# Front of an attention and expert kernel: identity made on GpSimd, both tiles of x transposed first, group 0's queries projected whole

### What does this kernel compute?

```python
# per sequence: x 256 x 128, context 256 x 128, 16 heads of 8
h = layernorm(x)
q, k, v = proj(h, wq, bq), proj(ctx, wk, bk), proj(ctx, wv, bv)
scores = where(mask == 0, -inf, q @ k.T / sqrt(8))
x = x + (softmax(scores) @ v) @ wo.T + bo
h = layernorm(x)
# 4 experts, top 2 of them by router_w, hidden width 2730
y = (silu(h @ gate_w + gate_b) * (h @ up_w + up_b)) @ down_w + down_b
out = x + sum over experts of (y * routing weight)
```

### Which lines change?

GpSimd writes the identity with an affine select, and the load of the constants leaves those 128 columns out. TensorE transposes both tiles of x into two banks before the first projection. Group 0's queries are projected, rounded and packed whole and second; before, the second tile of them went through late steps of its own. Two packs move between the halves of unit 0's tops, the sixth projection moves ahead of the values, and its rounding moves behind the first half of unit 0's exponentials. Two of twenty filler matmuls at the start go, and the two in the gaps.

```diff
-PROJ = [(1, 0), (1, 1), (0, 0), (0, 1), (1, 2), (0, 2), (1, 3), (0, 3)]
-FRONT_WARM, GAP_WARM, EARLY_WARM, TAIL_WARM = 20, 1, 2, 8
+PROJ = [(1, 0), (0, 0), (1, 1), (0, 1), (1, 2), (0, 2), (1, 3), (0, 3)]
+FRONT_WARM, EARLY_WARM, TAIL_WARM = 18, 2, 8
...
-        ident = cst[:, C_ID:C_ID + P]
+        ident = sb("ident", [P, P])[:, :]
...
-            sp.dma_start(cst[:, :], consts).then_inc(s_cst, 16)
+            sp.dma_start(cst[:, C_LO:C_ALL], consts[:, C_LO:C_ALL]).then_inc(s_cst, 16)
...
             pool.memset(one[:, :], 1.0).then_inc(s_pset, 1)
+            pool.wait_ge(s_pset, 2)
+            pool.affine_select(ident, one[:, :].to_broadcast([P, P]), pattern=[[1, P]], compare_op=ALU.is_equal,
+                               fill=0.0, base=0, channel_multiplier=-1).then_inc(s_ident, 1)
...
-            pool.wait_ge(s_late_pack, 1)
...
-            for n, g in PROJ[0:6]:
+            for n, g in PROJ[0:5]:
                 low_rows(n, g)
...
                     ins.then_inc(s_exp, 1)
+                    if (u, half) == (0, 0):
+                        low_rows(*PROJ[5])
...
-                    low_rows_late()
...
+            for t in range(QT):
+                copy_xnT(t)
             dve.wait_ge(s_cst, 16)
-            copy_xnT(0)
-            pack(*PROJ[0])
-            copy_xnT(1)
-            for n, g in PROJ[1:3]:
+            for n, g in PROJ[0:2]:
                 pack(n, g)
...
                 by_head(dve, 0, j, j + 2, 0).then_inc(s_qhd, 1)
-            pack(*PROJ[3])
...
+                    if u == 0 and half == 0:
+                        for n, g in PROJ[2:4]:
+                            pack(n, g)
...
-                if u == 1:
-                    pack_late()
...
             keep_warm(FRONT_WARM, warm_bank)
+            pe.wait_ge(s_ident, 1)
+            for t in range(QT):
+                transpose_xn(t)
             pe.wait_ge(s_wqk, 1)
             pe.wait_ge(s_ctx, 16)
             project(*PROJ[0])
-            pe.wait_ge(s_cst, 16)
-            transpose_xn(0)
-            project(*PROJ[1])
-            keep_warm(GAP_WARM, idle_bank)
-            pe.wait_ge(s_xnT, 1)
-            transpose_xn(1)
             pe.wait_ge(s_wqk, 2)
-            project(*PROJ[2])
-            keep_warm(GAP_WARM, idle_bank)
-            pe.wait_ge(s_xnT, 2)
-            project(*PROJ[3])
-
+            pe.wait_ge(s_xnT, QT)
+            for n, g in PROJ[1:4]:
+                project(n, g)
             pe.wait_ge(s_pack, packed(1, 0))
-            pe.matmul(late_bank, wqk[:, 0, 0, :, :].rearrange("p q c -> p (q c)"), xnT[:, P:S],
-                      start=True, stop=True).then_inc(s_late, 1)
             project(*PROJ[4])
...
                 if u == 0:
+                    project(*PROJ[5])
                     project_values()
                     pe.wait_ge(s_pack, packed(1, 1))
-                    for n, g in PROJ[5:8]:
+                    for n, g in PROJ[6:8]:
                         project(n, g)
```

More of the change, by code:

```diff
@@ L126, in program @@
         ovb, misc = [bank[6], bank[7]], bank[7]
-        xnT_bank, v_bank, warm_bank, idle_bank = bank[4], bank[3], bank[4], bank[1]
-        late_bank = bank[6][:, S:S + P]
+        xnT_bank, v_bank, warm_bank = [bank[4], bank[1]], bank[3], bank[4]
         inverse_bank, value_bank = bank[3], [bank[4], bank[0]]
@@ L150, in program @@
         s_raw = [sem(f"wraw_loaded{r}") for r in range(RAW_RING)]
-        s_pset, s_third = sem("pool_constants_made"), sem("epsilon_tuples_made")
+        s_pset, s_third, s_ident = sem("pool_constants_made"), sem("epsilon_tuples_made"), sem("identity_made")
         s_stat, s_var, s_rstd, s_xn = sem("stats_made"), sem("variance_made"), sem("rstd_made"), sem("xn_made")
@@ L155, in program @@
         s_qkhi, s_pack = sem("qk_low_rows_rounded"), sem("qk_packed")
-        s_late, s_late_lo, s_late_pack = sem("late_projected"), sem("late_low_rows_rounded"), sem("late_packed")
         s_warm, s_rspread = sem("warm_set"), sem("last_inverses_repeated")
@@ L192, in packed @@
             return PROJ.index((n, g)) + 1
-        def width(n, g):
-            return P if (n, g) == (0, 0) else S
         def by_head(engine, g, j0, j1, qt):
@@ L330, in low_rows @@
                 act.wait_ge(s_proj, packed(n, g) if g < G - 1 else len(PROJ))
-                w = width(n, g)
-                act.activation(qkhi[:, g, n, 0:w], proj_bank[n, g][:, 0:w], ACT.Identity, bias=bqk_sb[:, 1, n, g:g + 1],
+                act.activation(qkhi[:, g, n, :], proj_bank[n, g], ACT.Identity, bias=bqk_sb[:, 1, n, g:g + 1],
                                scale=cst[:, C_LO + n:C_LO + n + 1]).then_inc(s_qkhi, 1)
[L335 to L340, removed]
-            for n, g in PROJ[0:6]:
+            for n, g in PROJ[0:5]:
                 low_rows(n, g)
@@ L469, in pack @@
                 dve.wait_ge(s_qkhi, packed(n, g) if g < G - 1 else len(PROJ))
-                w = width(n, g)
-                dve.scalar_tensor_tensor(out=qkpack[:, g, n, 0:w], in0=proj_bank[n, g][:, 0:w],
-                                         scalar=bqk_sb[:, 0, n, g:g + 1], in1=qkhi[:, g, n, 0:w].bitcast(F32),
+                dve.scalar_tensor_tensor(out=qkpack[:, g, n, :], in0=proj_bank[n, g],
+                                         scalar=bqk_sb[:, 0, n, g:g + 1], in1=qkhi[:, g, n, :].bitcast(F32),
                                          op0=ALU.add, op1=ALU.subtract).then_inc(s_pack, 1)
[L475 to L480, removed]
             def copy_xnT(t):
                 dve.wait_ge(s_tx, t + 1)
-                dve.tensor_copy(xnT[:, t * P:(t + 1) * P], xnT_bank[:, t * P:(t + 1) * P]).then_inc(s_xnT, 1)
+                dve.tensor_copy(xnT[:, t * P:(t + 1) * P], xnT_bank[t][:, 0:P]).then_inc(s_xnT, 1)
             def make_values():
@@ L718, in project @@
             def project(n, g):
-                moving, w = ctx_sb if n else xnT, width(n, g)
-                pe.matmul(proj_bank[n, g][:, 0:w], wqk[:, n, g, :, :].rearrange("p q c -> p (q c)"), moving[:, 0:w],
+                moving = ctx_sb if n else xnT
+                pe.matmul(proj_bank[n, g], wqk[:, n, g, :, :].rearrange("p q c -> p (q c)"), moving[:, :],
                           start=True, stop=True).then_inc(s_proj, 1)
@@ L724, in transpose_xn @@
                 pe.wait_ge(s_xn, t + 1)
-                pe.transpose(xnT_bank[:, t * P:(t + 1) * P], xn[:, t, :], ident).then_inc(s_tx, 1)
+                pe.transpose(xnT_bank[t][:, 0:P], xn[:, t, :], ident).then_inc(s_tx, 1)
             def keep_warm(count, dst):
@@ L797, in weigh_values @@
                     pe.wait_ge(s_pack, len(PROJ))
-                    pe.wait_ge(s_late_pack, 1)
                     pe.wait_ge(s_vaug, 1)
```

### Where does the old version spend its time?

One profiled execution on the slowest core, in us unless ns is written; L12 is line 12 of the kernel. 1 busy time (PEld: TensorE's weight loads), 2 busy tenths in 40 slices (PEclk: granted clock), 3 DMA queues, 4 the chain that ended last, 5 costly groups with the idle time before them and its releaser, 6 DMA issues.

```text
span 138.8 us, 3196 instructions; the slowest of 8 cores (135.1 to 138.8 us)
## 1 busy us (share of the span) xinstructions
PE 132.4 (95%) x1089; PEld 125.0 (90%) x1089; DVE 99.9 (72%) x273; ACT 116.0 (84%) x250; POOL 99.7 (72%) x79
## 2 busy tenths in 40 slices
PE   7997899999999999999999999999999999999990
PEld 5575687776999999999999999999999999999990
DVE  0599999976378976858666786677657677765692
ACT  4559999967799988999989799989888999897650
POOL 4466999963199997788988687978685898877100
PEclk9999999999999888899988888888888998888998
DMA  4639930433017687644799654556566465100001
GB/s 78 163 51 303 324 124 0 120 115 112 0 28 194 197 213 165 205 131 139 206 234 282 204 167 154 146 176 164 175 159 186 131 212 159 54 0 0 5 0 38
DMA packets 8800, 19.14 MB, mean 138 GB/s; under 512 B 1224, under 2 KB 3024, under 8 KB 8784
## 3 DMA queue, kind: packets, MB, share of 16 engines
q1 hardware_dynamic: 8784, 18.94, 48.1%
HBM read 18.80 MB, written 0.14 MB: 136 GB/s over the span
## 4 chain that ended last, share of the span: by engine, by line
PE 86%; DVE 7%; DMA 2%; POOL 1%; issue 1%; SPq 1%; ACT 0%; DVEq 0%; ACTq 0%
PE bank L904 16%; PE bank L907 16%; PE bank L905 16%; PE bank L931 8%; PE bank L924 8%; PE bank L925 8%; PE bank L786 5%; PE bank L802 3%; PE bank L774 2%; DMA ctx_sb<-in_ctxT 2%; DVE qkpack L471 2%; DVE bank L524 2%; POOL qhead L201 1%; DVE qhead L201 1%; PE bank L720 0%
## 5 line engine op out<-in xcount | busy, mean ns | idle before, releaser
L294 POOL TENSOR_TENSOR wlo<-wraw,whi 128x768 fp32r<-128x768 f32 (+1 forms) x44 | 80.7, 1835 | 19.8 <-ACT whi L432 18.9
L670 DVE SCALAR_TENSOR_TENSOR bank<-bank,wbias,gact 128x256 f32<-128x256 f32 x84 | 37.3, 488 | 28.3 <-ACT gact L410 28.1
L904 PE MATMUL bank<-xhi,whi 128*128 128x256 f32 x172 | 51.3, 298 | 0.0
L907 PE MATMUL bank<-xlo,whi 128*128 128x256 f32 x172 | 51.2, 298 | 0.0
L905 PE MATMUL bank<-xhi,wlo 128*128 128x256 f32 x172 | 51.1, 297 | 0.0
L410 ACT ACTIVATE gact<-bank,wbias 128x256 f32<-128x256 f32 x88 | 37.2, 478 | 10.5 <-PE bank L907 10.1
L904 PEld LDWEIGHTS bank<-xhi,whi 128*128 128x128 f32 x172 | 36.1, 210 | 0.1
L907 PEld LDWEIGHTS bank<-xlo,whi 128*128 128x128 f32 x172 | 36.1, 210 | 0.0
L905 PEld LDWEIGHTS bank<-xhi,wlo 128*128 128x128 f32 x172 | 36.0, 210 | 0.0
L432 ACT ACTIVATE whi<-wraw 128x768 fp32r<-128x768 f32 (+1 forms) x41 | 34.8, 850 | 0.0
L687 DVE TENSOR_TENSOR hlo<-bank,hhi 128x512 fp32r<-128x512 f32 x40 | 27.3, 682 | 0.2
(11 more groups left out here) (125 smaller groups left out, 133.3 us busy)
## 6 DMA issues: line engine op xcount, KB each, us to landing
wraw<-in_wpair SPq DMA_DIRECT2D x40, 384.0 KB, 3.8
wraw<-in_wlast SPq DMA_DIRECT2D x4, 320.0 KB, 3.7
mixb<-shares SPq DMA_DIRECT2D x1, 512.0 KB, 5.7
mask_sb<-in_mask SPq DMA_DIRECT2D x2, 128.0 KB, 3.7
x<-in_x SPq DMA_DIRECT2D x1, 128.0 KB, 2.6
w<-in_wts SPq DMA_DIRECT2D x1, 128.0 KB, 2.7
ctx_sb<-in_ctxT SPq DMA_DIRECT2D x1, 128.0 KB, 3.4
w<-in_wts SPq DMA_DIRECT2D x2, 64.0 KB, 5.6
```

Of the source, the lines that this page charges most:

```text
L294: pool.tensor_tensor(lo[:, 0:w], raw[:, 0:w], hi[:, 0:w].bitcast(F32), ALU.subtract).then_inc(s_w, 1)
L670: ins = dve.scalar_tensor_tensor(out=dst, in0=src, scalar=bias, in1=gate, op0=ALU.add, op1=ALU.mult)
L904: pe.matmul(dst, hi, xhi[:, :], start=True, stop=False)
L907: return pe.matmul(dst, hi, xlo[:, :], start=False, stop=True)
```

### What were the times without the change?

| | |
|---|---|
| time, median of 3 runs | 141.6 us (141.44 to 143.11) |
| profiled execution | 140.74 us |
| its span, slowest of 8 cores | 138.8 us (cores 135.1 to 138.8) |
| PE busy | 132.4 us (95%) |
| ACT busy | 116.0 us (84%) |
| DVE busy | 99.9 us (72%) |
| POOL busy | 99.7 us (72%) |

### What was expected?

TensorE, continuously busy from about 15.3 us, was taken to set the end, released through VectorE's last query pack and GpSimd's product. Terms -0.28 + 0.1 + 0.3 gave about +0.1 us, so 141.6 us, range 140.9 to 142.4 us.

### What happened to the run time?

Run time stayed within half a per cent, up by 0.48%.

The kernel became slower by half a per cent: 142.39 us against 141.75 us for the kernel before (medians of 20 runs each), ratio 1.0048 with a 95% interval of 1.0033 to 1.0063, or 0.5 to 0.9 us. The profiled execution took 142.29 us with a span of 140.6 us. On that core x landed 0.5 us later than in the profile of the kernel before (3.39 against 2.87 us), so what follows compares distances, and for the verdict the medians over all eight cores. Up to 32 us the granted clock was 1.00 on every core of both profiles; behind that it differs from core to core in both, and the profiles are not compared there.

A forecast was written before the change was run, and what follows sets the result against it.

The forecast's parts named there:

- the sum: VectorE's line up to the last query pack: -0.28 + 0.1 + 0.3, about +0.1 us.
- TensorE sets the end: Attention stage from about 15.3 us: TensorE busy 15.68 of 15.70 us; only the moment it becomes continuously busy counts.
- An earlier identity: Kernel front: it doesn't start the first projection sooner, since that waits for the context, which the change leaves alone.
- The release: GpSimd's fourth query product, beginning at 14.20 us once VectorE has packed the last query group, releases TensorE's dense stretch.
- The copy: VectorE's line: the second copy of the transposed x goes ahead of the first pack into idle time, -0.28 us.
- The wait for the first scores: VectorE ahead of the first top: the pack that filled this wait moves behind the first two tops; about 0.3 us becomes idle.
- The whole pack: VectorE's line: group 0's query pack becomes whole, 128 more columns, costing about 0.1 us.
- The first exponentials: Unit 0's exponentials come near 1 us sooner, yet nothing on the releasing line needs them.
- The way to a slower kernel: Packs between the halves of tops delay GpSimd's product and TensorE's second scores by a whole product; clock drops: 144.6 us.
- The clock part: In the slower case, the clock drops in the gaps where filler matmuls went; slower by over 2% had chance 0.03.

### Why was the prediction wrong, and where it was right?

The forecast was no change, 141.6 us. Measured was a small but certain loss: 142.39 us against 141.75 us, ratio 1.0048 (1.0033 to 1.0063). The range of 140.9 to 142.4 us held it by 0.01 us, and that is luck: one term of the sum was too small, and the stall was not in it.

**The main cause** is the place of group 1's two packs. Between the halves of unit 0's tops they leave VectorE idle 0.38 us ahead of the first top, and they hold back GpSimd's products and with them TensorE's scores. With the two packs alone put back ahead of the tops, the scores of unit 3 came 0.57 us sooner behind the first pack in the median of the cores (8.53 in place of 9.10 us). Of this 0.46 us is the packs' place, as cores on which nothing else waited show (8.53 in place of 8.99 us). With one such pack alone moved late in the kernel before, they came 0.40 us later (9.05 in place of 8.65 us).

**The second cause** is a stall of VectorE, 0.45 to 0.47 us long, at the first top of unit 4. It hangs on the number of records ahead of it in VectorE's stream. The change shortened that stream by one record. With one tiny instruction added in idle time at the start, the stall was gone and the stretch from the scores of unit 3 to the first expert product fell from 19.93 to 19.62 us; with one redundant wait taken out of the kernel before, the stall appeared there and the stretch rose from 19.64 to 19.94 us.

**A smaller cost** is the new order: on four of eight cores the second pack, now that of group 0's queries, waited about 0.16 us for ScalarE's rounding, which made 0.11 us in the median of the scores of unit 3. No run took it away alone.

Together, from the first pack to the first expert product: -0.12 us for the rest of the new front, +0.46 for the packs, +0.11 for the second pack's wait, +0.29 for the stall, +0.74 us in all. The share of each in the time of the whole kernel was not resolved.

Step by step:

- *TensorE sets the end from about 15.3 us on, and the change counts by when it becomes dense.* Half right. Of the 0.74 us, 0.45 arise by the release of unit 3's scores. The other 0.29 arise inside the stage that was taken as fixed: in the 15.70 us from the scores of unit 3 on TensorE was busy 15.54 us, before 15.68. VectorE was nearly full there too, 14.92 us of 15.70 before: the chain of the changed kernel runs on VectorE from 19.84 to 27.5 us, once the stall had used up what slack it had.
- *An earlier identity doesn't start the first projection sooner, since that one waits for the context.* Right. On the slowest core it even began 0.56 us after the context had landed (0.14 us before), with both transpositions ahead of it on TensorE; what this costs ahead of the first pack was not told apart from the scatter of the cores.
- *The release is GpSimd's product for unit 3, behind the last query pack on VectorE.* Right, but for its number: it is GpSimd's third product, not its fourth. VectorE's line to it starts with the first pack at 6.65 us, not when the context lands at 5.15 us. With the mask conversion moved in GpSimd's queue the scores of unit 2 moved, and the product for unit 3 and the end did not (29.03 and 28.99 us), though the chain of waits of the changed kernel runs through that queue.
- *The sum on VectorE's line up to that pack, -0.28 + 0.1 + 0.3, about +0.1 us.* This is the step that failed: the sum was mis-sized, all to one side, and measured +0.34 us on the slowest core and +0.45 us in the median. The copy had held the line for 0.20 us only, as the next pack started at 7.25 us, before the copy had ended (7.05 + 0.28). The wait for the first scores was 0.38 us in the records, and by starts 0.46: the top began 0.80 us after the second by-head product, where that product had followed the first by 0.34. The whole pack cost about the 0.1 us assumed. That gives +0.36, near the +0.34 of the slowest core. The rest of the median is the second pack's wait for ScalarE's rounding, which the sum did not have.
- *The first exponentials come about 1 us sooner and release nothing.* Right in kind: behind the first pack they came 1.0 us sooner in the median (3.07 against 4.07 us). Putting the rounding back ahead of them changed no time that could be seen.
- *The way to a slower kernel, that the packs between the halves hold up GpSimd's product and TensorE's second scores, and the clock drops.* The first half of it happened in part: GpSimd's first product came 1.2 us later (3.92 against 2.72 us), more than a whole product of 1.04 us, and TensorE's second scores, those of unit 1, 0.6 us later (5.02 against 4.40). By the product for unit 3 only 0.45 us of this was left. The clock part did not: the granted clock was 1.00 up to 32 us on all cores of both profiles, and on a chip where it stayed near 1.00 throughout the kernels with this front and late packs were again slower, 132.7 against 131.9 us.
- *Missing from the sum altogether:* the stall, 0.29 us. The profile before does not show it at this place, since there the record with the same index is a wait that fell where VectorE's earlier work still ran. It does show a pause of much the same length at a later record, told below.

### What carries over to other kernels?

In these runs an instruction that filled another engine's answering time was free, and the same instruction behind the answer cost its full length: one pack moved cost 0.40 us. Before such a filler is moved, count the wait that it leaves by starts of instructions, not by busy time, and ask which third engine it feeds. When a trace shows a gap whose named releaser the program doesn't wait for, compare the same instruction on all cores and in a kernel with one instruction more: a difference of a few tenths of a per cent may come from where the instructions fall.

### What did the runs show of the hardware that was not expected?

VectorE stood still for 0.44 to 0.49 us at one fixed place of its instruction stream, on all eight cores of five kernels, with all its inputs ready: always when the first top of unit 4 was the record with index 59 in the trace. With that top at index 60, in three kernels, the idle time there was 0.03 to 0.07 us on 23 of 24 cores. On the last it was 0.52 us, but there the scores themselves came late; the top began 0.14 to 0.15 us after its scores on all 24. In these three the record with index 59 is the wait that stands ahead of that top, and if the same pause fell there, VectorE's earlier instructions were still running over it. The sweep was one position wide, and only the place was shown, not what the engine does in the pause.

The traces hold the same contrast a second time, 128 records on, at an expert's product of VectorE behind ScalarE's activation. First the kernel before, where it is the record with index 187, then the changed kernel, where it is index 186, the slowest core of each.

```profile
54.57 0.84 ACT L410 ACTIVATE gact<-bank,wbias 128x256 f32<-128x256 f32 x2 [0.34 <-PE bank L907]
...
55.91 0.88 DVE L670 SCALAR_TENSOR_TENSOR bank<-bank,wbias,gact 128x256 f32<-128x256 f32 x2 [0.70 <-ACT gact L410]
```

```profile
56.24 0.84 ACT L398 ACTIVATE gact<-bank,wbias 128x256 f32<-128x256 f32 x2 [0.34 <-PE bank L879]
...
57.20 0.90 DVE L649 SCALAR_TENSOR_TENSOR bank<-bank,wbias,gact 128x256 f32<-128x256 f32 x2 [0.32 <-ACT gact L398]
```

At index 187 it began 0.48 to 0.49 us after its last input was ready, on all eight cores of three kernels; at index 186 it began 0.10 us after, on all eight cores of the other five. So one record more or fewer moves a pause from one place to another; no run shows whether the one at 187 costs any time. The Trainium skill, "Runtime: NRT & Kernel Launch", section "Instruction fetch mechanics", says that a sequential stream is fetched ahead and that crossing from one block of 256 instructions to the next is mostly hidden. No run here shows whether this pause is a fetch; a pause that follows the index is there in any case, it is about 0.45 us long, and it was not hidden. The two places lie 128 records apart, so blocks of 256 records alone would not explain both.

A queue in the chain of waits need not be a cause: the chain of the changed kernel ran through three GpSimd instructions of 1.02 to 1.04 us each, and moving the middle one changed the first expert product by 0.04 us.
